# Issue order of the attention's loads and write-backs on one DMA queue: the second batch's write-backs and the third quad moved ahead

**Profile.** The page is one execution under the profiler, slowest core; times in us unless marked ns, Lnnn a source line. Parts: engine busy times, 40 slices in busy tenths (PEclk is TensorE's granted clock), DMA queues, the critical chain, the costliest instruction groups (busy, mean ns, idle before and its releaser), DMA issues.

```text
span 754.6 us, 10821 instructions
## 1 busy us (share of the span) xinstructions
PE 721.9 (96%) x4346; PEld 547.3 (73%) x4346; DVE 308.1 (41%) x507; ACT 221.8 (29%) x360; POOL 268.6 (36%) x244
## 2 busy tenths in 40 slices
PE   3999999999999999997899999989999999999998
PEld 1788888888888888863455565567888888888886
DVE  6521211122135576475787876737222111212111
ACT  4412210021201156614555644664121200111200
POOL 4666640056447266600041010104654510266400
PEclk9999999999999999997999999999999999999999
DMA  7122110012112215856765450010312200031011
GB/s 258 43 83 83 56 58 15 1 64 62 59 61 104 74 29 163 165 119 125 142 141 97 101 114 2 8 39 1 100 54 84 70 14 1 1 111 43 1 56 56
DMA packets 19602, 53.93 MB, mean 71 GB/s; under 512 B 2944, under 2 KB 3456, under 8 KB 17920
## 3 DMA queue, kind: packets, MB, share of 16 engines
q1 hardware_dynamic: 19552, 53.23, 26.0%
HBM read 42.48 MB, written 11.14 MB: 71 GB/s over the span
## 4 chain that ended last, share of the span: by engine, by line
PE 86%; DVE 4%; DMA 3%; ACT 3%; issue 2%; SPq 1%; POOL 1%; ACTq 0%; DVEq 0%
PE ps L1073 23%; PE ps L1075 23%; PE ps L1074 23%; PE ps L1312 4%; DMA ring<-m_t 2%; PE ps L1262 2%; ACT probs L736 2%; PE ps L1238 2%; DVE row_max L980 2%; PE ps L1248 1%; PE ps L1349 1%; PE ps L1325 1%; PE ps L1356 1%; DMA x<-x_in 1%; PE ps L1350 1%
## 5 line engine op out<-in xcount | busy, mean ns | idle before, releaser
L1073 PE MATMUL ps<-xt_hi,gu_hi 128*128 128x512 f32 x448 | 177.3, 396 | 0.2 <-issue 0.2
L1075 PE MATMUL ps<-xt_lo,gu_hi 128*128 128x512 f32 x448 | 176.6, 394 | 0.0
L1074 PE MATMUL ps<-xt_hi,gu_lo 128*128 128x512 f32 x448 | 176.0, 393 | 0.0
L582 POOL TENSOR_TENSOR act_lo<-act_f,act_hi 128x512 fp32r<-128x512 f32 x56 | 72.6, 1296 | 182.3 <-ACT act_hi L684 181.6
L903 DVE TENSOR_TENSOR act_f<-ps,silu_g 128x512 f32<-128x512 f32 x56 | 38.8, 692 | 229.4 <-PE ps L1075 136.9
L674 ACT ACTIVATE silu_g<-ps 128x512 f32<-128x512 f32 x56 | 33.6, 599 | 304.9 <-PE ps L1075 304.9
L736 ACT ACTIVATE probs<-ps 128x1024 f32<-128x1024 f32 x80 | 80.4, 1024 | 65.9 <-PE ps L1248 65.9
L1073 PEld LDWEIGHTS ps<-xt_hi,gu_hi 128*128 128x128 f32 x448 | 84.2, 188 | 19.9 <-issue 1.3
L1074 PEld LDWEIGHTS ps<-xt_hi,gu_lo 128*128 128x128 f32 x448 | 84.2, 188 | 19.3
L1075 PEld LDWEIGHTS ps<-xt_lo,gu_hi 128*128 128x128 f32 x448 | 84.2, 188 | 19.2
L980 DVE TENSOR_REDUCE row_max<-ps 128x2 f32<-128x768 f32 (+1 forms) x96 | 79.1, 865 | 30.3 <-PE ps L1262 30.2
(11 more groups left out here) (105 smaller groups left out, 860.1 us busy)
## 6 DMA issues: line engine op xcount, KB each, us to landing
raw<-w_gu SPq DMA_DIRECT2D x28, 512.0 KB, 3.2
stacks<-staged SPq DMA_DIRECT2D x32, 256.0 KB
ring<-stacks SPq DMA_DIRECT2D x32, 256.0 KB
raw<-w_down SPq DMA_DIRECT2D x28, 256.0 KB, 2.6
ring<-stacks SPq DMA_DIRECT2D x32, 128.0 KB
raw<-w_qkv SPq DMA_DIRECT2D x6, 512.0 KB, 3.2
x<-x_in SPq DMA_DIRECT2D x8, 256.0 KB, 7.5
out<-x SPq DMA_DIRECT2D x8, 256.0 KB, 2.0
```

Source lines behind the costliest of these rows:

```text
L582: nc.gpsimd.tensor_tensor(act_los[f][:, slot_of(c), at], act_fs[f][:, n % 2, :], act_his[f][:, slot_of(c), at].bitcast(F32), ALU.subtract) ...
L1073: nc.tensor.matmul(dst, w[0], v[0], start=first, stop=False)
L1074: nc.tensor.matmul(dst, w[1], v[0], start=False, stop=False)
L1075: return nc.tensor.matmul(dst, w[0], v[1], start=False, stop=last)
```

**Timings so far.**

| what | before |
|---|---|
| median of 3 runs | 754.74 us |
| profiled execution, its time / its span | 756.44 us / 754.6 us |
| TensorE (PE) busy | 721.9 us, 96% |
| VectorE (DVE) / ScalarE (ACT) / GpSimd (POOL) busy | 308.1 / 221.8 / 268.6 us |
| DMA moved | 53.93 MB, mean 71 GB/s |
| first quads loaded, issue from | 305.58 us |
| write-back of tile 4, issue from / issuing takes | 313.46 us / 2.44 us |
| first shift load, issue from / issuing takes | 332.07 us / 2.67 us |
| second scores (group 0), first instruction | 336.6 us |
| second, third, fourth shift load, issue from | 340.65, 354.68, 364.87 us |
| two halves of quad 4, issue from / seventh shift load | 387.60 us / 392.97 us |

**Task.**

```python
x = x + 0.5 * ffn(layernorm(x), ln_w, gate_w, up_w, down_w)     # 512 -> 1792 -> 512, silu(g) * u
x = x + attention(layernorm(x), w_qkv, q_ln, k_ln, w_out)
x = x + 0.5 * ffn(layernorm(x), ln_w, gate_w, up_w, down_w)

# attention: 32 heads of 16
qkv = clip(x @ w_qkv.T, -8, 8);  q, k, v = split(qkv)
q, k = layer_norm(q) * w + b, layer_norm(k) * w + b
scores = q @ k.T / 4 + slope[head] * (pos_k - pos_q), masked above the diagonal
out = softmax(scores) @ v @ w_out.T
```

**Patch.** The write-back of tile 5, the first half of quad 2 and the constants of ring buffer 2 are issued ahead of the first shift load. The write-backs of tiles 6 and 7 come one to two steps earlier. The second half of quad 2 follows the first shift load. From step 3 on, one half of a quad is issued in each step, so that the halves of quad 4 are issued in steps 5 and 6, where both were issued in step 6. The lists are gone; every transfer, its size and its waits are the same.

```diff
-LATE_CONSTANTS = {1: 2, 3: 3}
-HALVES_AT = {1: ((2, 0),), 2: ((2, 1),), 3: ((3, 0),), 4: ((3, 1),), 6: ((4, 0), (4, 1)), 7: ((5, 0),), 8: ((5, 1),),
-             9: ((6, 0),), 10: ((6, 1),), 11: ((7, 0),), 12: ((7, 1),)}
-WRITES_AT = {1: ((5, (0, 1)),), 2: ((5, (2, 3)),), 3: ((6, (0, 1)),), 4: ((6, (2, 3)),), 5: ((7, range(4)),)}
...
                 write_staged(QT)
+                write_staged(QT + 1)
+                load_quad(2, 0)
+                load_constant(2, 0)
+                load_constant(2, 1)
                 for s in range(1, NG + 1):
                     load_shift(s - 1)
-                    if s in LATE_CONSTANTS:
-                        load_constant(LATE_CONSTANTS[s], 0)
-                        load_constant(LATE_CONSTANTS[s], 1)
-                    for Q, e in HALVES_AT.get(s, ()):
-                        load_quad(Q, e)
-                    for t, parts in WRITES_AT.get(s, ()):
-                        write_staged(t, parts)
+                    if s == 1:
+                        load_quad(2, 1)
+                        write_staged(QT + 2, (0, 1))
+                    elif s == 2:
+                        write_staged(QT + 2, (2, 3))
+                        write_staged(QT + 3, (0, 1))
+                    elif s == 3:
+                        write_staged(QT + 3, (2, 3))
+                        load_constant(3, 0)
+                        load_constant(3, 1)
+                    if s >= 3 and (s + 3) // 2 < QUADS:
+                        load_quad((s + 3) // 2, (s + 1) % 2)
```

**Estimate beforehand.** The prediction took TensorE in program order, with waits put in by transfers, as the bound. Terms +4 - 3 - 2, plus 1 to 2 us for interleaving, gave about +0.8 us: 755.5 us, range 749.5 to 760.5.

**After the run.** Run time went up by 0.93%.

The changed kernel takes 762.36 us (median of 4 runs, 762.01 to 762.81) beside 755.59 us of the kernel before (4 runs, 753.68 to 756.52): a ratio of 1.0093 (95% interval 1.0070 to 1.0116), some 6.8 us slower. The profiled executions are 760.70 and 756.44 us, so the two traces show 4.3 us of it. The write-backs of tile 6 come two steps earlier than before, those of tile 7 two and three.

The account below looks back on a forecast made before the run.

Parts of the forecast that it names:

- TensorE in program order, with its waits for the shift rows: Around the change: TensorE's program order sets the time; three late shift loads cost it 6.1 us in all.
- a new wait of about 5 us: First shift load, before step 2: queue some 5 us behind, rows land near 341 to 342 us; net term +4.
- 12 us of transfer: Ahead of the first shift load: about 2.0 MB moved there, at 171 and 151 GB/s, takes some 12 us.
- 7 us of free DMA time: Before the second scores first start: DMA free about 7 us up to 336.6 us, from shares of 0.59 and 0.75.
- 1 us of the new wait: At the first shift load's new wait: 1 us is covered by row maxima that VectorE still owes.
- the second load's wait: Second shift load, before step 3: no longer late, so its wait of about 3 us goes; term -3.
- step 3 starts only 1 to 2 us late: Start of the third step: 1 to 2 us later than before, after the new wait and the old one's end.
- the fourth load's wait: Fourth shift load: its wait stays, since as many bytes stand before it; no term in the sum.
- the seventh load's wait: Seventh shift load: its wait goes, about 2 us, because quad 4's halves are issued one step apart; term -2.
- 1 to 2 us come from large transfers: Shift load interleaved with the large transfers issued right behind it: adds 1 to 2 us.
- the fast side: Idle DMA time takes all moved bytes, no new wait, three old ones and low clock gone: 748 us; faster 0.22.
- The sum: Over all shift loads: +4 - 3 - 2 leaves -1 us, plus 1 to 2 us for interleaving: about +0.8 us.

Follow-up runs that it names:

- the run with 11.0 us of them: Kernel before with only the front part of the change, the work put ahead of the first shift load: 763.33 us, ratio 1.0084.
- one with 11.3 us: Whole change, but in step 3 the write-back half of tile 7 goes behind the constants and half quad: 760.14 us, ratio 1.0032.

**Why the prediction was wrong.**

The main cause of the measured 762.36 us (ratio 1.0093) is the 2 MB put ahead of the first load of shift rows: one 1 MB write-back to DRAM, half a quad and some constants. The small load is issued at 332 us as before, but its 32 rows move only at 342 to 344 us, and TensorE stands idle for 8.0 us at the start of step 2, with its clock at the lower level behind it. With this front part alone in the old kernel it took 763.33 us, ratio 1.0084. With the whole change but the write-back put behind that small load, it took 757.02 us beside 757.3 us of the kernel before, ratio 1.0009. The price of the front part isn't fixed: with the whole change, but the order inside step 3 as before, it was a ratio of 1.0032.

- **That TensorE in program order, with its waits for the shift rows, bounds this stretch:** right. No compute instruction was added, and the time went roughly with the sum of these waits: 6.1 us before, 13.1 us in the changed kernel, 6.7 us with the write-back behind. It isn't their sum alone, as waits for VectorE went away (3.1 us) and the low clock was not the same.
- **That a new wait of about 5 us arises, with the load landing near 341 to 342 us:** the mechanism was right and the size too small; the release came at 344.8 us and the wait was 8.0 us. This is the step that failed. I had set 12 us of transfer, at the mean rate, against 7 us of free DMA time, read as 1 minus the mean share (0.41 in 326 to 332 us). But a write-back alone shows a share of 0.52 at 203 GB/s: it fills about half of the engines and leaves the rest empty, and the rows moved only once the transfers ahead of them were through. That the small load runs on the busy half is inferred, since no packet carries its engine's number. An estimate for those engines: the write-back of tile 4 moves until about 330.7 us, that of tile 5 for 5.4 us more, the half quad takes 4.6 us (768 KB at the 171 GB/s of a full DMA) and the constants some 2 us, which ends at 342.7 us. The 5.4 and the 2 us are read from the changed kernel's own trace, so that this end fits is no test. The tests are two further runs. With the write-back taken out from ahead, the same sum gives 337.5 us, and the rows moved at 336 to 338 us with a wait of 2.3 us, where the mean share gives no wait at all. With the half quad and the constants taken out instead, a first wait of 2.8 us was left.
- **That 1 us of the new wait is covered by VectorE's row maxima:** it wasn't; VectorE's last instruction ended at 339.9 us, and TensorE waited until 344.8 us.
- **That the second load's wait goes and step 3 starts only 1 to 2 us late:** the wait went, but the third shift load was issued 4.1 us late, as the first wait was larger.
- **That the fourth load's wait stays, since as many bytes stand before it:** the bytes are the same and the wait grew from 2.2 to 5.0 us. Their order counted: with the constants and the half quad ahead of the write-back again, the wait was 2.3 us, and the kernel took 760.14 us (ratio 1.0032).
- **That the seventh load's wait goes, for about 2 us:** right; it was 1.2 us of wait, and the lateness fell by 2.2 us there. With both halves of quad 4 in one step again the kernel took 767.23 us, ratio 1.0120, with a wait of 2.4 us at that place.
- **That 1 to 2 us come from large transfers issued right behind the small load:** no run separates this term. In the changed kernel the 32 rows moved within two microseconds once they began, and the release came at 344.8 us.
- **The low clock after an idle stretch** was counted only for the fast side. The granted clock was 0.50 from 344 to 350 us and 0.54 from 374 to 380 us after the two idle stretches, where the kernel before had only one stretch under 0.7 (0.57, 350 to 356 us). By an estimate from TensorE's busy time and the granted clock of each microsecond from 326 to 470 us, the low clock cost 6.4 us in the changed kernel and 4.9 us in the kernel before. In the run with the front part alone it cost 10.2 us.

The sum came to +0.8 us, where 6.8 us were measured and 4.3 us stand between the two traces; the time is above the range's upper end of 760.5 us. In the traces, the lateness of the shift loads grew by 7.7 us at the first wait (forecast 4), fell by 5.5 up to the fourth load (forecast 3), grew by 4.1 at the fourth load's wait (forecast 0) and fell by 2.2 at the seventh's (forecast 2). The first new wait was put 3 us too small, and the growth of the fourth load's, 2.8 us, was put at nothing. That the fast side was unlikely held.

What stays open: why no row of the small load moved before 336 us when it had a queue to itself; that the small load's engines are those of the write-back; and the 2.5 us between what the medians and what the two traces show of the loss.

**What to carry to other kernels.**

A small transfer that the next step waits for had to wait here for what was queued ahead of it. Adding up the time of each transfer on its own engines forecast that wait better (2 to 3 us for 2.3) than bytes over a mean rate against the free part of a mean share (none): a share of 0.5 can be half of the engines full. Bulk transfers that no one needs soon belong behind the small one, even where the DMA looks idle before it (1 MB put back behind it brought the kernel back to the time of before). A second queue didn't help here while the engines were full. And the length of the waits isn't their whole price: the run with 11.0 us of them took longer than one with 11.3 us, and TensorE's granted clock was low for longer in it.

**What the runs showed of the hardware that was not expected.**

- A write-back from 128 partitions to a DRAM view with an outermost size of 8 keeps the DMA share at 0.52 to 0.53 and moves 203 GB/s; with quad loads beside it on the other engines the sum reached 373 GB/s in one microsecond.
- Four 4 KB DMAs on a queue of their own beside a full queue, the last issued at 334.9 us, landed at 345.6 us, no sooner than in the full queue itself (344.8 us).
- Four DMAs of constants took 2.54 us to issue right behind two write-backs, and 1.44 us with none right ahead.
- Eight writes of 256 KB took 11.35 us to issue one after the other behind the quad loads, where four took 2.44 us; in one run, where eight took 12.65 us, the small load behind them was issued 0.7 us late.
